# Expert units: one two-bank maximum for the third and fourth strips

### What does this kernel compute?

```python
def expert_step(acc, params):
    qw, qb_, kw, kb_, vw, vb_, ow, ob_, g = params
    q = (x @ qw.T + qb_).reshape(B, S, H, Dh).transpose(0, 2, 1, 3)
    k = (x @ kw.T + kb_).reshape(B, S, H, Dh).transpose(0, 2, 1, 3)
    v = (x @ vw.T + vb_).reshape(B, S, H, Dh).transpose(0, 2, 1, 3)
    scores = jnp.einsum('bhqd,bhkd->bhqk', q, k) * scale
    p = jax.nn.softmax(scores, axis=-1)
    o = jnp.einsum('bhqk,bhkd->bhqd', p, v)
    o = o.transpose(0, 2, 1, 3).reshape(B, S, E) @ ow.T + ob_
    return (acc + o * g[..., None], None)
out, _ = jax.lax.scan(expert_step, jnp.zeros_like(x), (qW, qb, kW, kb, vW, vb, oW, ob, gates))
```

### What does the change do?

The maxima of strips 0 and 1 stay as they are, one operation for each bank. Those of strips 2 and 3 of a step are taken by one operation that reads both banks (128 x 1024) and writes four maxima per partition. It waits until both strips are scored, and adds 2 to `ex_max_taken` at its end. TensorE's program is untouched. The change acts on the 64 expert units only, 4 times in each.

```diff
+            def maxima(k):
+
+                dve.wait_ge(done["ex_scored"], 16 * (u + 1) + 4 * k + 4)
+                M = negM[:, k // 2, :, :].rearrange("p t (r c) -> p r t c", c=32)[:, 2:4, :, SHIFT_ROW[ORDER[k]]]
+                dve.tensor_reduce(M, PAIR[:, :, :].rearrange("p i (t s) -> p i t s", t=NT), X_AXIS, ALU.max, negate=True).then_inc(done["ex_max_taken"], 2)
+
...
                 if nx:
-                    maximum(k, 2)
-                    maximum(k, 3)
+                    maxima(k)
```

### What did one profiled run look like?

How to read it: one execution, slowest core, us unless ns; L and a number is a source line. 1 busy time by engine, 2 the same in 40 slices (tenths; PEclk the granted TensorE clock), 3 DMA queues, 4 the chain that set the end, 5 groups by cost and what they waited for, 6 DMA issues and landing times.

```text
span 2687.8 us, 58756 instructions
## 1 busy us (share of the span) xinstructions
PE 2338.2 (87%) x24102; PEld 1574.5 (59%) x24102; DVE 1691.0 (63%) x3980; ACT 1137.3 (42%) x1655; POOL 913.5 (34%) x1092
## 2 busy tenths in 40 slices
PE   4756799997899589999999999999976884998999
PEld 4733577776455355655555555555544663665776
DVE  3787355552778568888888878888655555763111
ACT  3024233331233236666666656666533340343343
POOL 0236123332677344444444444444221003320000
PEclk8579899996899779999999999999978886998999
DMA  3025123221110000000000000000000001000000
GB/s 130 1 87 181 58 85 95 70 79 49 36 33 25 4 1 5 2 5 2 5 2 5 2 5 5 2 5 2 1 1 1 1 1 63 2 2 1 1 9 9
DMA packets 71527, 71.91 MB, mean 27 GB/s; under 512 B 51040, under 2 KB 64480, under 8 KB 68832
## 3 DMA queue, kind: packets, MB, share of 16 engines
q1 hardware_dynamic: 68944, 66.36, 7.6%
q10 hardware_dynamic: 2320, 1.79, 0.2%
HBM read 43.90 MB, written 24.25 MB: 25 GB/s over the span
## 4 chain that ended last, share of the span: by engine, by line
PE 49%; DVE 13%; issue 2%; ACT 1%; POOL 1%; DMA 1%; POOLq 0%; SPq 0%; DVEq 0%; PEldq 0%; another core or an unknown queue 0%; ACTq 0%
PE turned L418 8%; PE values L433 7%; DVE negM L717 6%; PE pair L412 5%; PE pair L1647 4%; PE turned L1629 4%; PE misc L485 3%; PE misc L514 1%; PE turned L588 1%; PE misc L466 1%; PE misc L522 1%; PE turned L1547 1%; DVE acc L763 1%; PE turned L1359 1%; DVE negM L788 1%
## 5 line engine op out<-in xcount | busy, mean ns | idle before, releaser
L690 ACT ACTIVATE PX<-turned 128x1024 f32<-128x1024 f32 (+1 forms) x640 | 615.4, 1001 | 551.8 <-PE turned L418 339.9
L717 DVE TENSOR_REDUCE negM<-pair 128x2 bf16<-128x512 f32 x1024 | 668.7, 693 | 166.3 <-PE pair L412 152.1
L418 PE MATMUL turned<-qs,qk 32*128 32x256 f32 x4096 | 350.9, 401 | 21.4 <-ACT PX L690 15.9
L412 PE MATMUL pair<-kf_bf,qk_bf 32*128 32x256 bf16 x2048 | 323.6, 273 | 13.5 <-DVE negM L717 6.0
L418 PEld LDWEIGHTS turned<-qs,qk 32*128 32x128 f32 x4096 | 247.5, 185 | 77.2 <-issue 65.0
L433 PE MATMUL values<-PX,values_of_heads 128*32 128x256 f32 x4096 | 274.9, 386 | 0.2 <-ACT PX L690 0.2
L914 POOL TENSOR_SCALAR qs<-mix,keep 128x256 f32<-128x256 f32 x160 | 149.2, 941 | 334.5 <-PE turned L418 313.9
L933 POOL TENSOR_TENSOR qk_bf<-mix,head_mask 128x1024 bf16<-128x1024 f32 x80 | 154.2, 1928 | 184.2 <-ACT mix L699 130.8
L412 PEld LDWEIGHTS pair<-kf_bf,qk_bf 32*128 32x128 bf16 x2048 | 132.3, 93 | 142.1 <-DVE negM L717 112.7
L916 POOL TENSOR_SCALAR qk<-mix,head_mask,setup_sum 128x256 f32<-128x256 f32 x320 | 173.4, 555 | 0.0
L433 PEld LDWEIGHTS values<-PX,values_of_heads 128*32 128x32 f32 x4096 | 107.0, 109 | 94.2 <-issue 43.4
(11 more groups left out here) (472 smaller groups left out, 4337.4 us busy)
## 6 DMA issues: line engine op xcount, KB each, us to landing
values_of_heads<-relay_on SPq DMA_DIRECT2D x16, 576.0 KB, 4.2
relay_mixed<-mix SPq DMA_DIRECT2D x8, 640.0 KB, 3.0
PX<-relay_mixed SPq DMA_DIRECT2D x8, 640.0 KB, 4.4
relay_on<-late SPq DMA_DIRECT2D x4, 1152.0 KB, 5.2
relay_on<-mix SPq DMA_DIRECT2D x4, 1152.0 KB, 5.2
relay_v<-V64s SPq DMA_DIRECT2D x4, 1040.0 KB, 5.6
relay_v<-late SPq DMA_DIRECT2D x4, 1040.0 KB, 5.6
V64s<-relay_v SPq DMA_DIRECT2D x4, 1040.0 KB, 7.4
```

What stands on the lines that cost most here:

```text
L412: mm = pe.matmul(PAIR[:, r % 2, t * S:(t + 1) * S], qm_bf[v % 2][strip(r), ORDER[k], t * P:(t + 1) * P], kf_bf[v % 2][strip(r), :], start= ...
L418: mm = pe.matmul(bank[r][:, t * S:(t + 1) * S], km[u % 2][strip(r), ORDER[k], t * P:(t + 1) * P], qs[u % 2][strip(r), k // 2, :], start=t ...
L690: act.activation(PX[:, slot:slot + 2, 0:cols], ST[half][:, :, 0:cols], ACT.Exp, scale=8 ** -0.5).then_inc(done["ex_exped"], 1)
L717: dve.tensor_reduce(negM[:, k // 2, :, 32 * r + SHIFT_ROW[ORDER[k]]], PAIR[:, r % 2, :].rearrange("p (t s) -> p t s", t=NT), X_AXIS, ALU.m ...
```

### How fast was the old version?

| what | value |
|---|---|
| time, median of 3 executions | 2692.34 us (2682.09 to 2700.28) |
| time of the profiled execution | 2689.62 us |
| its span | 2687.8 us |
| PE busy, whole span | 2338.2 us (87%) |
| DVE busy, whole span | 1691.0 us (63%) |
| ACT busy, whole span | 1137.3 us (42%) |
| stretch 960 to 1925 us: PE, DVE, ACT busy | 931.32, 796.15, 593.09 us |
| granted TensorE clock in that stretch | 0.99 |
| the expert maxima (L717) | 1024 operations, 686 to 700 ns each, started between 960.0 and 1924.9 us |
| chain that ended last, whole span | PE 49%, DVE 13%; DVE negM L717 6% |

### What was predicted before the run?

It took TensorE and VectorE, both nearly full, to bound the expert stage; about 0.95 us for each of 64 units gave +61 us, taken as +55 us after absorption: 2747 us, range 2712 to 2785.

### Faster or slower?

Slower: a run takes 2.2% more time than it did.

With the change the kernel takes 2747.91 us (median of 4, 2736.99 to 2753.43) against 2692.36 us before (median of 4): a ratio of 1.0225, 95% interval 1.0194 to 1.0256, or 55.6 us slower. The profiled execution took 2753.43 us, its span was 2751.6 us. VectorE's busy time over the span fell from 1691.0 to 1675.7 us and its instructions from 3980 to 3724, as the change meant; TensorE runs the same 24102 matmuls.

A forecast was written before the change was run, and what follows sets the result against it.

The forecast's parts named there:

- TensorE and VectorE are both nearly full, and neither has much slack: Expert stage: the loop alternates between score matmuls and maxima on two PSUM banks, with little slack on either engine.
- The joint operation takes 1.23 us, 0.06 us less than a pair: VectorE's maxima of strips 2 and 3: one operation estimated at 1.23 us against 1.29 us for two in a row.
- Step 2 costs 0.55 us through the joint wait, and TensorE pays it at strip 0 of step 3: Step 2: joint maxima can't start before about 1210.35 and end at 1211.6 instead of 1211.04; TensorE's next strip 0 waits.
- Steps 0, 1 and 3 cost 0.10, 0.15 and 0.15 us: Steps 0, 1 and 3: joint maxima wait for strip 3, delaying TensorE's next strip 0 by 0.1, 0.15 and 0.15 us.
- 0.95 us a unit, 61 us in all, less something absorbed: 55 us: Sum over 64 expert units: +61 us, taken as +55 us because TensorE already waited for VectorE in places.
- The other side: Joint operation drops to 1.0 us, late strips are absorbed: three steps gain about 0.09 us each, 17 us, 2675 us.

### Why was the prediction right, and where its terms were off?

**The main cause.** A step scores four strips: 0 and 2 share one PSUM bank, 1 and 3 the other. "Joint" is the one operation of the change that takes the maxima of strips 2 and 3 from both banks. Time went from 2692.36 to 2747.91 us because the joint operation ties two banks that were handed over one by one: it starts only when the later strip is scored and frees the earlier strip's bank only at its own end. With two single operations and just these two waits, no joint operation at all, the kernel took 2748.05 us, 1.0224 of before, where the change measured 1.0225 (the intervals are 0.3 to 0.5% wide to either side). The tie hurts mainly in one place of each unit, step 2 of steps 0 to 3: with the joint operation in step 2 alone the kernel was 1.75% slower (2736.15 us), with it in the other three steps 0.44% (2697.29 us).

**Why step 2.** VectorE has the normalisation's work (it divides by the softmax sums and multiplies by the gate) between the maxima of strips 0 and 1 there, so strip 1's maxima end late and strip 3's scores wait for them: its weights load at 1209.80 where strip 2's matmuls began at 1209.32 in the trace of before. VectorE filled that time with strip 2's maxima. The joint operation leaves VectorE idle instead, 0.55 us in the trace of after, and the next score of strip 0, which shares strip 2's bank, waits for its end. Step 3 then takes 4.71 us instead of 4.08 us.

**Why the two waits cost more together.** In the trace of before, strip 2's maxima in step 2 are the middle one of three operations:

```profile
1209.74 0.70 DVE L717 TENSOR_REDUCE negM<-pair 128x2 bf16<-128x512 f32 x1
```

They ended at 1210.44, 0.06 us ahead of step 3's turned scores. The next matmul that needed this bank, strip 0's, started 0.56 us after those scores, at 1211.06. Where it had to wait, it started about 0.05 us behind the release, so the release had 0.57 us to spare.

| two single operations or the change | release later by | strip 0's first matmul later by | strip 1's first matmul later by | unit longer by |
|---|---|---|---|---|
| first held until strip 3 is scored | 0.48 | 0.00 | 0.14 | 0.16 us |
| both banks freed at the end of the second | 0.69 | 0.13 | 0.29 | 0.28 us |
| the joint operation of the change | 1.09 | 0.52 | 0.68 | 0.73 us |

(The matmuls are counted from the start of step 3's turned scores, as medians over the units.) The spare 0.57 us pays once. A late start alone stays inside it for strip 0 and costs only what it takes from the other bank: the maxima of strip 3 end later, and strip 1's weight load stands right behind them. A late release alone goes past it by 0.13 us. Both together go past it by 0.52 us. So the two alone cost 0.55% and 0.78% of the kernel, and together 2.25%, more than their sum.

**The prediction, step by step.**

- *TensorE and VectorE are both nearly full, and neither has much slack.* Half right. Between 960 and 1925 us before, TensorE was busy for 97% of the time and VectorE for 83%, and strip 2's bank came free 0.57 us earlier than it had to in step 2. The term for steps 0, 1 and 3 below misses by such slack.
- *The joint operation takes 1.23 us, 0.06 us less than a pair.* An estimate for which the prediction gave no working, and right: 1.231 us, and a pair 1.29 to 1.30 us. The Trainium skill, "VectorE: DVE Perf Modes", section "The perf-mode tier table", says that a reduction has only the one-element-per-cycle mode; by that the second bank costs its full length, and the trace agrees: 512 more elements took 1231 - 693 = 538 ns, 1.05 ns each. The saving had no effect, since the joint operation also started 0.07 us later behind the same release than the first of two single operations with the same waits.
- *Step 2 costs 0.55 us through the joint wait, and TensorE pays it at strip 0 of step 3.* Right in place and mechanism, a little small: with the joint operation in step 2 alone a unit is 0.63 us longer. The 0.55 us is how much later VectorE would be done; what TensorE had to wait for was the release of strip 2's bank alone before, so its load moved by more, 0.73 us. The prediction's own rows say this too: from 1210.85 to 1211.6.
- *Steps 0, 1 and 3 cost 0.10, 0.15 and 0.15 us.* This term was mis-sized. With the joint operation in these steps alone a unit is 0.10 us longer, 0.09 of it from step 1's into step 2, not 0.40. Two things were smaller than predicted. The wait for strip 3 was taken as half of the 0.41 us of four matmuls, 0.20 us; but the two strips are scored nearly together, and two single operations held until strip 3 was scored started only 0.05 us later in these steps (0.47 instead of 0.42 us after strip 2's first matmul). The joint operation started at 0.54 us and, being shorter, ended 0.05 to 0.09 us later than the pair, where 0.15 us was predicted. And TensorE's load of strip 0 did move, by 0.10, 0.29 and 0.13 us behind steps 0, 1 and 3, but its first matmul stayed 0.56 us behind the turned scores after steps 0 and 3 and moved by 0.08 us only after step 1. From step 3 into step 0, for instance, the joint maxima ended at 1224.07 and the load stood at 1224.18, while turned matmuls ran from 1223.71 to 1224.71:

```profile
1222.84 1.23 DVE L724 TENSOR_REDUCE negM<-pair 128x4 bf16<-128x1024 f32 x1 [1.03 <-PE pair L412]
...
1223.71 1.00 PE L418 MATMUL turned<-qs,qk 32*128 32x256 f32 x11
...
1224.18 0.09 PEld L412 LDWEIGHTS pair<-kf_bf,qk_bf 32*128 32x128 bf16 x1 [0.16 <-issue]
```

- *0.95 us a unit, 61 us in all, less something absorbed: 55 us.* The sum ends well, but its parts don't. The median unit went from 15.00 to 15.73 us and lost 0.73 us, 46.7 us in all; the 6 us taken off as absorbed had no row behind them. The measured 55.6 us meets the predicted 55 us partly by luck: the overestimate in steps 0, 1 and 3 was made up by about 9 us outside the regular units that the sum didn't have and whose cause stays open.
- *The other side: a joint operation of about 1.0 us, with TensorE's late scores absorbed.* It didn't come to pass: the operation is 1.23 us long, and the late scores behind step 2 were not absorbed.

### What carries over to other kernels?

Joining two operations on two double-buffered banks into one also joins their hand-overs: the first waits for the later producer, and the first bank comes free at the end of both. Look for the pair of which one half was used to fill the time until the other was ready, since there the whole gap comes back; and compare each bank's release with the instruction that needs it next, because the time to spare pays for one such delay but not for two (here 0.57 us against delays of 0.48 us, 0.69 us, and 1.09 us together). Follow both banks: an operation that starts late in one delays the operation behind it in the other. The gain on the other side is only what two operations in a row really cost beyond one long one, not the fixed part of one operation: here 0.07 us, and the joint operation started as much later.

### What did the runs show of the hardware?

One operation on 512 elements takes 0.693 us, two in a row 1.30 us and one on 1024 elements 1.231 us. If the time of one operation grows evenly with its length, the length-free part is 693 - 538 = 155 ns, an estimate from these two rows. Joining two saved 65 to 70 ns and not 155, since a second operation in a row began 0.61 us after the first, 0.09 us ahead of that one's recorded end. The Trainium skill, "VectorE: DVE Perf Modes", section "The TRN2 errata — SBUF-src ops pay a fixed extra latency per instruction", says that the latency of SBUF shows between instructions, so that one large tile pays it once and many small tiles pay it each time. The trace agrees only in part: these operations read PSUM, and of their own length-free part of 155 ns less than half was saved.

The joint operation also started later behind its release. In all four steps the median from strip 3's last score matmul to the start of the maxima was 0.37 to 0.41 us for it, and 0.30 to 0.34 us for the first of two single operations under the same waits.

TensorE's clock fell behind a stall at a change of expert. Windows of the change's trace (us, then busy time and count of PE, PEld, DVE, ACT and POOL, then granted clock, DMA share and GB/s):

```profile
1204.80:1209.00 4.20, 2.03 (x32) 0.77 (x24) 2.92 (x5) 2.21 (x3) 1.17 (x3) 1.00 0.20 51
1209.00:1210.30 1.30, 1.05 (x4) 0.68 (x4) 0.00 (x0) 0.00 (x0) 0.00 (x0) 1.00 0.00 0
1210.30:1214.20 3.90, 3.90 (x37) 2.31 (x36) 1.40 (x2) 2.27 (x4) 2.46 (x2) 0.56 0.00 0
1214.20:1225.00 10.80, 10.14 (x124) 5.57 (x120) 8.35 (x15) 4.93 (x7) 3.92 (x6) 1.00 0.01 2
```

The projection waited 2.42 us for the expert's weights and had them at 1209.25. From 1210.30 on the granted clock had a mean of 0.56, close to the lower level of 1.2 GHz out of 2.4 GHz, for 3.9 us, and the 16 value products took 1.65 us instead of 1.07 us. Before the stall and from 1214.20 on it was 1.00.

```profile
1209.25 1.13 PE L485 MATMUL misc<-on,expert 128*128 128x256 f32 x4 [2.42 <-DMA expert<-experts]
...
1212.66 1.65 PE L433 MATMUL values<-PX,values_of_heads 128*32 128x256 f32 x16
```

In the profiled executions units at a change of expert were at times 3 to 5 us longer than the others: 1 of 7 before and 2 after the change. In the five experiments they were 2 (joint in steps 0, 1 and 3), 3 (joint in step 2), 2 (late start), 1 (late release) and 5 (both waits). Each of these units had such a wait of TensorE for the weights, of 1.4 to 2.4 us, and a stretch at about half the clock behind it. The filling of the stage also ran at 0.76 of full clock after the change and 0.82 before. Whether the change brings more such drops, or whether single executions differ in them anyway, stays open, as there is one profile of each kernel. This is the likely place of what the sum of regular units leaves unexplained, about 9 of the 55.6 us, but it isn't shown.
